# The order of ACT's and DVE's work ahead of the first units, and a later start of B's gathers, in a low-rank gated FFN

### What is the reference?

```python
def lora_add(base, inp, A, B):                 # A, B picked per batch
    t = einsum('bri,bni->bnr', A[idx], inp)
    return base + einsum('bor,bnr->bno', B[idx], t) * 0.5
gate = lora_add(x @ W_gate.T, x, A_gate, B_gate)      # 512 -> 1376
up   = lora_add(x @ W_up.T,   x, A_up,   B_up)
act  = silu(gate) * up
down = lora_add(act @ W_down.T, act, A_down, B_down)  # 1376 -> 512
w    = (weight_q - zero_point) * scale                # int4 groups of 128, 512 x 512
out  = x + down @ w.T + bias
```

### Which lines change?

On ACT, B of tiles 0 and 1 and t of the first half now come ahead of the third weight tile; the silu and high part of units 0 and 1, then t of the second half and B of tile 2 are written out ahead of the loop. On DVE, B of tile 0, t of the first half, B of tile 1, unit 0's product, the third weight tile, unit 1's product, t of the second half and B of tile 2 come in this order, and the low parts of units 0 and 1 behind them. On POOL, B's gathers wait until the last part of x has landed.

```diff
--- before.py
+++ after.py
@@ -330,6 +330,7 @@
 
             pool.wait_ge(rows_made, 3)
             gather(a_nat[:, :, :].rearrange("p c m -> p (c m)"), a_gu, rows[:, PAIRS:PAIRS + 1], a_landed)
+            pool.wait_ge(x_landed[2 * KT - 1], 16)
             for p in range(PAIRS):
                 gather(b_raw[0:KL, p, 0:EARLY, :].rearrange("p j m -> p (j m)"), b_early, rows[0:KL, p:p + 1],
                        b_landed[0])
@@ -423,15 +424,21 @@
                 short_part(h)
             for i in range(2):
                 a_part(i)
-            w_part(2)
             b_part(0)
             b_part(1)
             t_part(0)
-
-            for u in range(UNITS):
+            w_part(2)
+            silu_part(0)
+            silu_part(1)
+            act_part(0)
+            act_part(1)
+            t_part(1)
+            b_part(2)
+
+            for u in range(2, UNITS):
                 j = u // 2
                 silu_part(u)
-                if j + 2 < FT and u != 1:
+                if j + 2 < FT:
                     if u % 2 == 0:
                         b_part(j + 2)
                     else:
@@ -439,8 +446,6 @@
                 if u == 12:
                     wd_part(0)
                 act_part(u)
-                if u == 1:
-                    t_part(1)
                 if u == 2:
                     act.wait_ge(ad_landed, NB * 16)
                     for h in range(2):
@@ -603,16 +608,22 @@
                 short_part(h)
             for i in range(2):
                 a_part(i)
-            w_part(2)
             b_part(0)
-            b_part(1)
             dve.wait_ge(mask_made, 4)
             t_part(0)
-
-            for u in range(UNITS):
+            b_part(1)
+            up_part(0)
+            w_part(2)
+            up_part(1)
+            t_part(1)
+            b_part(2)
+            act_part(0)
+            act_part(1)
+
+            for u in range(2, UNITS):
                 j = u // 2
                 up_part(u)
-                if j + 2 < FT and u != 1:
+                if j + 2 < FT:
                     if u % 2 == 0:
                         b_part(j + 2)
                     else:
```

### What did one profiled run look like?

How to read it: one execution, slowest core, us unless ns; L and a number is a source line. 1 busy time by engine, 2 the same in 40 slices (tenths; PEclk the granted TensorE clock), 3 DMA queues, 4 the chain that set the end, 5 groups by cost and what they waited for, 6 DMA issues and landing times.

```text
span 241.3 us, 2878 instructions
## 1 busy us (share of the span) xinstructions
PE 232.5 (96%) x1130; PEld 197.1 (82%) x1130; DVE 101.0 (42%) x146; ACT 79.9 (33%) x120; POOL 47.2 (20%) x49
## 2 busy tenths in 40 slices
PE   8989679999999999999999999999999999999995
PEld 7769668888888888888888888888888888888885
DVE  3972757695233344644444222167520711103222
ACT  5762374873222223533333222274300500000000
POOL 3677730000000000000000000003992001950000
PEclk9999959999999999999999999999999999999999
DMA  5997899058020203000000000185520003601232
GB/s 180 382 259 259 282 246 227 9 175 277 9 87 0 87 0 119 14 0 0 3 0 0 0 3 0 20 327 217 198 87 0 0 3 107 241 0 44 91 124 92
DMA packets 9164, 25.15 MB, mean 104 GB/s; under 512 B 1344, under 2 KB 2240, under 8 KB 8640
## 3 DMA queue, kind: packets, MB, share of 16 engines
q1 hardware_dynamic: 7408, 18.88, 22.7%
q0 software_dynamic: 1312, 5.83, 9.3%
q10 hardware_dynamic: 432, 0.27, 0.4%
HBM read 22.61 MB, written 2.10 MB: 102 GB/s over the span
## 4 chain that ended last, share of the span: by engine, by line
PE 86%; DMA 5%; ACT 2%; DVE 2%; issue 2%; POOL 2%; ACTq 0%
PE gate_ps L744 19%; PE up_ps L744 19%; PE gate_ps L819 11%; PE up_ps L819 11%; PE gate_ps L852 4%; PE up_ps L852 3%; DMA b_raw<-in_b_early,rows 3%; PE gate_ps L753 2%; PE td_ps L852 2%; PE up_ps L753 2%; PE td_ps L768 2%; PE td_ps L770 2%; PE up_ps L757 2%; PE gate_ps L757 2%; DMA w_raw<-in_w_gu 2%
## 5 line engine op out<-in xcount | busy, mean ns | idle before, releaser
L540 DVE TENSOR_TENSOR actf<-up_ps,silu 128x512 f32<-128x512 f32 (+1 forms) x21 | 14.5, 690 | 64.0 <-ACT silu L399 58.5
L399 ACT ACTIVATE silu<-gate_ps 128x512 f32<-128x512 f32 (+1 forms) x21 | 12.5, 596 | 71.3 <-PE gate_ps L757 71.3
L347 POOL CAST wq_val<-wq_int 128x512 f32<-128x512 int32 x4 | 4.9, 1226 | 134.4 <-DVE wl_lo L659 134.4
L744 PE MATMUL gate_ps<-xt_hi,w_hi 128*128 128x512 f32 x72 | 19.6, 394 | 0.0
L744 PE MATMUL gate_ps<-xt_lo,w_hi 128*128 128x512 f32 x72 | 19.3, 390 | 0.0
L744 PE MATMUL up_ps<-xt_lo,w_hi 128*128 128x512 f32 x72 | 19.3, 390 | 0.0
L744 PE MATMUL up_ps<-xt_hi,w_hi 128*128 128x512 f32 x72 | 19.3, 390 | 0.0
L546 DVE TENSOR_TENSOR act_lo<-actf,act_hi 128x512 fp32r<-128x512 f32 (+1 forms) x22 | 15.0, 684 | 3.4 <-ACT act_hi L404 3.4
L744 PEld LDWEIGHTS gate_ps<-xt_lo,w_hi 128*128 128x128 f32 x72 | 13.5, 188 | 3.0
L744 PEld LDWEIGHTS gate_ps<-xt_hi,w_hi 128*128 128x128 f32 x72 | 13.5, 188 | 3.0
L744 PEld LDWEIGHTS up_ps<-xt_lo,w_hi 128*128 128x128 f32 x72 | 13.5, 188 | 2.8
(11 more groups left out here) (169 smaller groups left out, 454.1 us busy)
## 6 DMA issues: line engine op xcount, KB each, us to landing
w_raw<-in_w_gu SPq DMA_DIRECT2D x10, 512.0 KB, 3.9
wd_raw<-in_w_dn SPq DMA_DIRECT2D x4, 640.0 KB, 4.9
x_raw<-in_x_t SPq DMA_DIRECT2D x8, 256.0 KB, 5.3
zs_in<-in_zs SPq DMA_DIRECT2D x4, 512.0 KB, 5.2
res<-in_x SPq DMA_DIRECT2D x8, 256.0 KB, 4.4
out_y<-res SPq DMA_DIRECT2D x7, 256.0 KB, 2.1
wq_int<-in_wq SPq DMA_DIRECT2D x1, 1024.0 KB, 5.5
wl_raw<-in_w_tail SPq DMA_DIRECT2D x4, 192.0 KB, 4.3
```

The costliest lines, as they stand in the source:

```text
L399: nc.scalar.activation(silu[0:m, u % 2, :], unit_ps[u][0][0:m, :], ACT.Silu).then_inc(silu_done, 1)
L540: nc.vector.tensor_tensor(actf[0:m, u % 2, :], unit_ps[u][1][0:m, :], silu[0:m, u % 2, :], ALU.mult).then_inc(act_done, 1)
L744: mm(ps[:, :], w[:, w_slot(j), k, g, :], v[:, k, cols_of(h)], start=n + k == 0, stop=False)
```

### What were the times without the change?

| what | value |
|---|---|
| time, median of 3 runs | 243.28 us (242.06 to 243.92) |
| profiled execution: time, span | 243.33 us, 241.3 us |
| TensorE (PE) busy | 232.5 us, 96% of the span |
| DVE, ACT, POOL busy | 42%, 33%, 20% |
| chain that ended last, by engine | PE 86%, DMA 5%, ACT 2%, DVE 2% |
| first gather of B issued; last part of x cast on ACT | 8.94 us; 11.4 us |

### Faster or slower?

Change in run time: +1.6%.

| kernel | time, median | ratio to before (95% interval) | profiled span |
|---|---|---|---|
| before | 243.55 us (242.06 to 243.92, 4 runs) | 1 | 241.3 us |
| after | 247.22 us (246.63 to 247.38, 4 runs) | 1.0164 (1.0121 to 1.0207) | 245.3 us |

A forecast was written before the change was run, and what follows sets the result against it. Bound: TensorE held by small work on ACT and DVE. Removing 6.4 us there meets the late gathers: projection at 48.2 against 50.87, less 2.5 for the clock, leaves 0.2 us (1.2 if landing at 42). Predicted 242.3 us, range 239.0 to 244.6.

The forecast's parts named there:

- The idle time ahead of the first adapters goes: At TensorE's wait for t's last cast: 3.93 us idle and 2.5 us of slow clock vanish, together 6.4 us.
- The gain runs into the landing of the late gathers: At B's fourth tile on ACT: TensorE arrives at 44.5 us, but its first projection waits until 48.2, idling 3.7 us.
- The late gathers land at 43 us: B's late gathers: landing at about 42 before; the wait for x pushes gathers about 2 us back; landing taken at 43.
- The tile's term: In the late gathers' landing: the sixth weight tile's load moves behind the gathers, which takes 1 us off.
- The clock falls again in the new wait and costs 2.5 us: At TensorE's first projection: 3.7 us idle lowers the clock again, costing 2.5 us; without that, 4 to 6 us remain.
- The sum: Up to TensorE's first projection and the slow clock behind it: of 2.7 us gained, 0.2 stay; landing at 42 leaves 1.2.
- The way to slower that the prediction named: Late gathers land at 46, projection starts at 51.2 with slow clock behind: about 246.1 us; slower by over 1% 0.11.

### Why was the prediction wrong?

The main cause of the slowdown: after the reordering ACT and DVE come to the fourth tile of B some ten microseconds before its gathers have landed, and all that they have queued behind it, among it what TensorE needs for its first projection, stands still. The gathers' wait for x and a weight load in their midst move that landing from about 42.6 to 47.9 us, so TensorE idles for 8.9 us and then runs at half clock for a while, which is more than the reordering had won: it had brought TensorE to the projection 6.7 us earlier, at 44.3 instead of 51.0 us. With only the fourth B tile moved behind unit 3's work on both engines, the same late gathers cost nothing and the kernel took 237.86 us, ratio 0.9782 to the kernel before.

- **The idle time ahead of the first adapters goes.** Right. It was forecast that 3.9 us of waiting and 2.5 us of slow clock vanish and that TensorE comes to its first projection at 44.5 us; it came at 44.31. From the first adapters to unit 4's weights the kernel before needs 5.61 us and the changed one 3.32, so the slow clock had cost 2.3 us. A wait of 1.2 us for the adapters' A, which shrank to 0.2, was not in the sum.
- **The gain runs into the landing of the late gathers, and the projection follows 5.2 us behind it.** Right: 53.18 - 47.94 = 5.24 us, and 5.25 with the wait for x taken out, 5.23 with the sixth weight tile held back.
- **The late gathers land at 43 us.** This is the step that failed, by 4.9 us. The forecast took a landing at 42 us for the kernel before, put 2 us on it for the wait for x, and came to 43 because the sixth weight tile would move behind the gathers and so out of their way, which takes 1 us off. They landed at 47.94: 42.6 in the kernel before, 3.0 us of later issue (the last late gather went from 29.89 to 32.92) and 2.3 us of a longer way to landing (15.0 against 12.7). The tile's term had the wrong sign and is the largest error, 3.3 of the 4.9 us. The load of that tile (512 KB) waits for the low part of the third weight tile, which the change puts back; it went out at 30.65 us, between the second and the third late gather, where it went out at 25.15, ahead of them all, before. With that load held until the gathers had landed, the last one took 12.0 us and the kernel 244.46 us. The forecast left out that the wait for x, by moving the gathers back, puts them around that load: with the wait taken out the load was issued at 30.82 us, 0.4 us behind the last gather, which then took 13.0 us. Behind the gathers the load costs them less, but their way did not become shorter than the 12.7 us before, as the forecast had it.
- **The clock falls again in the new wait and costs 2.5 us.** Right in kind: the granted clock falls to 0.50. From the projection to unit 6's adapters the kernel before needs 5.94 us and the changed one 7.80, so it cost 1.9 us here; it cost 2.8 with the wait for x taken out and 2.6 with the sixth tile held.
- **The sum.** The forecast's sum was 50.87 - 48.2 - 2.5 = 0.2 us won; its time of 242.3 us is 1.0 below the 243.28 us of the kernel before, nearer to the 1.2 us that a landing at 42 would leave. Measured: the projection starts 2.15 us later, counted from 51.03, where the kernel before got to it in its chain of waits; the clock adds 1.86; together 4.0 us, which is the whole difference of the spans, 245.3 - 241.3. Nothing behind that place changes it. The lines are, of the kernel before and then of the changed one:

```profile
51.03 0.23 PE td_ps L768
...
56.97 0.24 PE gate_ps L753 x2
```

```profile
53.18 0.80 PE td_ps L777
...
60.98 0.24 PE gate_ps L762 x2
```

- **The rest of the sum, with the landing as forecast.** With the wait for x taken out of the changed kernel the gathers landed at 43.37 us, close to the 43 of the forecast. The projection then came at 48.62 (forecast 48.2), TensorE's wait was 4.1 us (3.7), the clock cost 2.8 (2.5), and the span was 0.4 us longer than before (0.2 shorter). So it is the landing that failed, and not the chain behind it.
- **The way to slower that the prediction named** was a landing at 46 us with 246.1 us. That is what happened, with the landing at 47.9 and 247.22 us; slower by over 1% had a chance of 0.11.

What each part does by itself: the new order without the wait for x took 243.52 us (ratio 1.003, interval 0.9991 to 1.0069); the wait for x with the old order took 244.00 us (1.0052, interval 1.0021 to 1.0082), because it only delays t there (5.5 us idle instead of 3.9); the late gathers land 0.6 us before ACT comes to them. Together they give 1.0164: the wait costs most where the new order has brought TensorE up to the late gathers.

Not tried was the changed kernel with both the wait for x taken out and the fourth B tile moved, so it is open whether the 2.2% that the move of the tile won over the kernel before would grow.

### What carries over to other kernels?

Before a wait is taken away, look for the next transfer that the engines behind it will meet, and work out its landing from both ends: the issue times that the change moves, and the other loads that it sets free or holds back into the same stretch. In an engine's program, a step that waits for a transfer belongs behind all work that does not need it; here the same late data cost 8.9 us in one place and nothing one unit later. A wait put on the first of a row of gathers, issued back to back, arrives nearly whole at the last of them: between kernels that differ in the wait for x alone, 3.1 us at the first were 2.5 at the last, and 2.8 were 2.3.

### What did the runs show of the hardware?

The time to landing of one load depends strongly on what is in flight beside it: the same 512 KB weight tile landed in 3.3 us once the gathers were done and in 10.5 us beside them, and the last gather in 12.0 us without that load and in 15.0 beside it (13.9 in another kernel with the load at the same place). The Trainium skill says that DMAs from the sync, scalar and GpSimd queues end up on the same 16 DMA engines and interleave (DMA: Bandwidth & Descriptors, Issuing engines are not separate DMA queues). The trace agrees by these numbers.

TensorE's clock stood at 1.00 in 44 to 46 us, though the engine had been idle since 44.31, was 0.59 in 46 to 48 and 0.50 (the lower level, 1.2 GHz) until past 56 us, though TensorE had been at work again since 53.18; it read 1.00 (2.4 GHz) again in 58 to 60 us. In the kernel with the fourth B tile moved, where the longest wait on TensorE was 1.1 us, it stayed at 1.0 over the whole span.
